# Final token sum of a mixture-of-experts block: groups of 256 tokens, all terms added in PSUM by TensorE

## The edit

A group is now 256 tokens, two neighbouring tokens on each partition: a load brings 4 KB and a store takes 1 KB for each partition. TensorE adds all terms of a group in one PSUM bank: four products of the identity with the loaded rows (256 columns each), four with the residual and four with the overflow part (64 output partitions, 128 columns each; the identity's and `pover`'s columns are picked with a stride of two, to put tokens 2p and 2p+1 on partition p). ScalarE copies the bank to SBUF. VectorE and GpSimd have no part in it. Loads of c_d wait for the store of the same group, ordered by the same SyncE queue.

```diff
@@ -230,10 +230,8 @@
         yS1 = xg
         y127 = z3T
 
-        cb = [big[:, 512 * k:512 * k + 512] for k in range(RC)]
-        csum2 = prob
-        acc, acc2, outS = (big[:, 512 * RC + P * RC * k:512 * RC + P * RC * (k + 1)]
-                           .rearrange("p (b d) -> p b d", d=P) for k in range(3))
+        cb = [big[:, 1024 * k:1024 * k + 1024].rearrange("p (a k d) -> p a k d", a=2, k=TOPK) for k in range(RC)]
+        outS = big[:, 8192:8192 + 256 * RC].rearrange("p (b w) -> p b w", w=2 * P)
 
 
         core = ctx.enter_context(nc.psum_tensor("core", [P, 4, 512], F32))
@@ -328,7 +326,7 @@
 
         s_cld, CLD = s_ids, 32 * (TILES0 // RING) + 16 * (E1 // (2 * RING))
         s_pot, s_poT = sem("s_pot"), sem("s_poT")
-        s_ov, s_acc, s_cs, s_fin = sem("s_ov"), sem("s_acc"), sem("s_cs"), sem("s_fin")
+        s_ov, s_fin = sem("s_ov"), sem("s_fin")
         s_out, OUT = s_yld, 16 * (E1 // RING)
 
         N_LOADS = 2 * 17 + 4
@@ -596,31 +594,25 @@
 
             for k in range(RING):
                 sp.wait_ge(s_ysc[k], SC + 16 * ((TILES0 + E1) // RING))
-            c_v4 = c_d.rearrange("(t k) d -> t k d", k=TOPK)
-
-            def load_c(i, k):
-                if positive(n := (i * RC + k) - RC + 1):
-                    sp.wait_ge(s_cs, n)
-                    sp.nop(nofuse=True)
-                sp.dma_start(cb[k].rearrange("p (k d) -> p k d", k=TOPK),
-                             c_v4[bass.ds((i * RC + k) * P, P), :, :]).then_inc(s_cld[k], 16)
-
-            def store_out(i, k):
-                sp.wait_ge(s_fin, i * RC + k + 1)
+            c_v4 = c_d.rearrange("(j p a k) d -> j p a k d", p=P, a=2, k=TOPK)
+            out_v = out.rearrange("(j p a) d -> j p (a d)", p=P, a=2)
+
+            def load_c(j):
+                sp.dma_start(cb[j % RC], c_v4[j]).then_inc(s_cld[j % RC], 16)
+
+            def store_out(j):
+                sp.wait_ge(s_fin, j + 1)
                 sp.nop(nofuse=True)
-                sp.dma_start(out[bass.ds((i * RC + k) * P, P), :], outS[:, k, :])\
-                    .then_inc(s_out[k], 16)
-
+                sp.dma_start(out_v[j], outS[:, j % RC, :]).then_inc(s_out[j % RC], 16)
+
+            for j in range(RC):
+                load_c(j)
+            for j in range(NPAIR):
+                store_out(j)
+                if j + RC < NPAIR:
+                    load_c(j + RC)
             for k in range(RC):
-                load_c(0, k)
-            for i in range(NB // RC - 1):
-                for k in range(RC):
-                    store_out(i, k)
-                    load_c(i + 1, k)
-            for k in range(RC):
-                store_out(NB // RC - 1, k)
-            for k in range(RC):
-                sp.wait_ge(s_out[k], OUT + 16 * (NB // RC))
+                sp.wait_ge(s_out[k], OUT + 16 * (NPAIR // RC))
             sp.wait_ge(s_c0, 16 * n_c)
 
 
@@ -1019,17 +1011,29 @@
 
             pe.wait_ge(s_y127d, 32)
 
-            def step_c(i, k):
-                u = Unit(0, i, RC, k)
-                q, b = k % 2, i * RC + k
-                if positive(n := u.count(1, -1)):
-                    pe.wait_ge(s_acc, n)
-                rows = slice(E1 * q, E1 * q + E1)
-                mm(bank[2 + q][:, 0:P], pover[rows, b - q:b - q + 2, :].rearrange("p b e -> p (b e)"),
-                   y127[rows, :], start=True, stop=True).then_inc(s_ov, 1)
-
-            for j in range(NB):
-                step_c(j // RC, j % RC)
+            def sums(j):
+                b = bank[j % 4]
+                if positive(n := j - 3):
+                    pe.wait_ge(s_fin, n)
+                pe.wait_ge(s_cld[j % RC], CLD + j // RC * 16 + 16)
+                for k in range(TOPK):
+                    mm(b[:, 0:2 * P], ident, cb[j % RC][:, :, k, :], start=(k == 0), stop=False,
+                       skip_group_check=True)
+                for a in range(2):
+                    for q in range(2):
+                        rows = slice(E1 * q, E1 * q + E1)
+                        mm(b[rows, a * P:a * P + P], ident[:, a::2], xres[:, 2 * j + q, :],
+                           start=False, stop=False, skip_group_check=True)
+                for a in range(2):
+                    for q in range(2):
+                        rows = slice(E1 * q, E1 * q + E1)
+                        last = mm(b[rows, a * P:a * P + P],
+                                  pover[rows, 2 * j:2 * j + 2, :].rearrange("p b e -> p (b e)")[:, a::2],
+                                  y127[rows, :], start=False, stop=True, skip_group_check=True)
+                last.then_inc(s_ov, 1)
+
+            for j in range(NPAIR):
+                sums(j)
 
 
 
@@ -1221,6 +1225,16 @@
             ring_rounds(act, E1, tile1, end1)
 
 
+            def total(j):
+                if positive(n := j // RC * 16):
+                    act.wait_ge(s_out[j % RC], OUT + n)
+                act.wait_ge(s_ov, j + 1)
+                af(outS[:, j % RC, :], bank[j % 4][:, 0:2 * P], ACT.Copy).then_inc(s_fin, 1)
+
+            for j in range(NPAIR):
+                total(j)
+
+
 
 
         @block.gpsimd
@@ -1396,20 +1410,6 @@
             pool.wait_ge(s_c0, 16 * (CROWS // (4 * P)))
             for j in range(E1):
                 scatter(Unit(TILES0, 0, RING, j), j % RING, c_d, xg1_i[j % LOADS][:, P:P + 1], yS1)
-
-
-            def step_c(i, k):
-                u = Unit(0, i, RC, k)
-                pool.wait_ge(s_cld[k], CLD + u.i * 16 + 16)
-                pool.nop(nofuse=True)
-                if positive(n := u.count(1, -1)):
-                    pool.wait_ge(s_fin, n)
-                    pool.nop(nofuse=True)
-                g_.tensor_tensor(csum2[:, k % 2, 0:256], cb[k][:, 0:256], cb[k][:, 256:512],
-                                 ALU.add).then_inc(s_cs, 1)
-
-            for j in range(NB):
-                step_c(j // RC, j % RC)
 
 
 
@@ -1997,25 +1997,6 @@
             ring_rounds(dve, E1, tile1, end1)
 
 
-            def step_c(i, k):
-                u = Unit(0, i, RC, k)
-                q = k % 2
-                dve.wait_ge(s_ov, u.count(1, 1))
-                v_.tensor_tensor(acc[:, k, :],
-                                 xres[:, bass.ds(i * RC + k, 1), :].rearrange("p o d -> p (o d)"),
-                                 bank[2 + q][:, 0:P], ALU.add).then_inc(s_acc, 1)
-                dve.wait_ge(s_cs, u.count(1, 1))
-                v_.tensor_tensor(acc2[:, k, :], csum2[:, q, 0:P], csum2[:, q, P:2 * P], ALU.add)
-                after()
-                if positive(n := i * 16):
-                    dve.wait_ge(s_out[k], OUT + n)
-                v_.tensor_tensor(outS[:, k, :], acc[:, k, :], acc2[:, k, :], ALU.add)\
-                    .then_inc(s_fin, 1)
-
-            for j in range(NB):
-                step_c(j // RC, j % RC)
-
-
 CST_WIDTH = 238 + 80 + 512 + 128 + 6
 CSTI_WIDTH = 256 + 8 + 8
 
```

## The computation

```python
def _L1_ffn_ref(hidden_states, router_w, w1, w2):
    E, K, I, CAP = 64, 4, 64, 128
    ...
    top_p, top_i = jax.lax.top_k(probs_all, K)
    ...
    buf = jnp.zeros((E, CAP, h)).at[expert_id, pos].set(perm_x)
    h1 = jnp.einsum('ech,ehf->ecf', buf, w1)
    g = jax.nn.silu(h1[..., :I]) * h1[..., I:]
    y = jnp.einsum('eci,eih->ech', g, w2)
    perm_y = y[expert_id, pos]
    out = jnp.zeros((T, h)).at[token_idx].add(perm_y * perm_probs[:, None])
...
x = x + _L1_ffn_ref(_layernorm(x, axis=-1), ...)
```

## Baseline

| | |
|---|---|
| time, median of 3 | 2292.82 us (2292.26 to 2299.28) |
| profiled execution, its own time | 2273.15 us |
| its span | 2271.4 us |
| mean granted TensorE clock | 0.952 |
| busy share PE, DVE, ACT, POOL | 91%, 76%, 73%, 68% |
| HBM read, written | 51.92 MB, 56.80 MB |

### One profiled run, no edit

One profiled execution on the slowest core, in us unless ns is written; L12 is line 12 of the kernel. 1 busy time (PEld: TensorE's weight loads), 2 busy tenths in 40 slices (PEclk: granted clock), 3 DMA queues, 4 the chain that ended last, 5 costly groups with the idle time before them and its releaser, 6 DMA issues. The chain is left out here.

```text
span 2271.4 us, 88487 instructions
## 1 busy us (share of the span) xinstructions
PE 2065.2 (91%) x32872; PEld 1764.9 (78%) x32872; DVE 1719.4 (76%) x5979; ACT 1662.6 (73%) x3618; POOL 1552.3 (68%) x2525
## 2 busy tenths in 40 slices
PE   6998999986996999999999999999999999984855
PEld 4777777765995888888888888888888888873633
DVE  4887787874654688888888888888888888875658
ACT  4665666654763798898889888888988988884510
POOL 1555565554663577888788877888888887865766
PEclk9999999997997999999999999999999999997975
DMA  7131111102210011111101101011100000000357
GB/s 132 42 63 48 36 51 39 21 11 64 72 52 8 24 42 46 33 41 40 38 27 36 36 25 36 22 35 48 35 8 6 7 7 7 5 3 8 97 176 234
DMA packets 112918, 99.99 MB, mean 44 GB/s; under 512 B 40778, under 2 KB 82798, under 8 KB 112494
## 3 DMA queue, kind: packets, MB, share of 16 engines
q1 hardware_dynamic: 95854, 78.57, 12.7%
q0 software_dynamic: 16640, 15.76, 2.4%
HBM read 51.92 MB, written 56.80 MB: 48 GB/s over the span
## 5 line engine op out<-in xcount | busy, mean ns | idle before, releaser
L1850 DVE TENSOR_REDUCE rdx<-core 128x16 f32<-128x1920 f32 (+1 forms) x128 | 284.6, 2224 | 99.3 <-PE core L819 99.3
L1332 POOL DMA_INDIRECT xs_d<-xpay,dest x256 | 278.4, 1088 | 85.5 <-issue 80.2
L1152 ACT ACTIVATE kbd<-core 128x1024 f32<-128x1024 f32 (+1 forms) x256 | 248.1, 1021 | 24.7 <-PE core L859 18.7
L1232 POOL TENSOR_SCALAR st_h<-st_h 128x1 f32<-128x1 f32 x192 | 44.6, 232 | 221.0 <-DVE st_h L1559 156.5
L819 PEld LDWEIGHTS core<-pTm,qT 32*128 32x128 f32 x4096 | 125.9, 186 | 57.3 <-issue 47.5
L1178 ACT ACT_TABLE_LOAD x128 | 164.2, 1283 | 2.3
L1132 ACT ACT_TABLE_LOAD x124 | 159.1, 1283 | 2.2
L1513 DVE TENSOR_REDUCE rdx<-core 128x8 f32<-128x960 f32 x128 | 141.7, 1147 | 13.9 <-PE core L662 12.4
L805 PE MATMUL pair<-zT,wq 128*128 128x128 f32 x1024 | 149.7, 290 | 1.8 <-ACT zT L1119 1.8
L852 PE MATMUL core<-qT,pTm 32*128 32x128 f32 (+1 forms) x4096 | 150.4, 284 | 0.0
L819 PE MATMUL core<-pTm,qT 32*128 32x128 f32 (+1 forms) x4096 | 149.8, 283 | 0.4 <-ACT pTm L1157 0.4
(11 more groups left out here) (271 smaller groups left out, 6662.1 us busy)
## 6 DMA issues: line engine op xcount, KB each, us to landing
c_d<-big SPq DMA_DIRECT2D x64, 256.0 KB, 2.5
big<-c_d SPq DMA_DIRECT2D x64, 256.0 KB
qT<-xs_d SPq DMA_DIRECT2D x72, 64.0 KB
xs_d<-big SPq DMA_DIRECT2D x8, 520.0 KB, 2.8
yb<-y_d SPq DMA_DIRECT2D x64, 64.0 KB, 1.8
xs_d<-xpay,dest POOLq DMA_INDIRECT x256, 2.3
big<-in_w SPq DMA_DIRECT2D x8, 512.0 KB, 3.8
out<-big SPq DMA_DIRECT2D x64, 64.0 KB
```

The lines of the kernel that those rows point to most:

```text
L1152: af(pTb[0:u.T, 2 * k:2 * k + 2, :], core[0:u.T, 2 * k:2 * k + 2, :], ACT.Exp, scale=SCALE).then_inc(s_pexp, 1)
L1332: g_.indirect_dma_start(out=xs1_d, out_offset=bass.IndirectOffsetOnAxis(ap=dest[:, v.bs, k:k + 1], axis=0), in_=xpay[:, v.bs, k, :], in_of ...
L1850: v_.tensor_reduce(nm_part[0], core[:, :, 0:4 * T].rearrange("p g (c t) -> p g c t", c=4), AX.X, ALU.max, negate=True).then_inc(s_part, 1)
```

## Measured

New time over old: 1.0115, so slower.

The changed kernel takes 2318.84 us (median of 6, 2313.53 to 2336.09) against 2294.98 us (median of 6, 2291.13 to 2299.28) of the kernel before: ratio 1.0115, 95% interval 1.0092 to 1.0138, slower by 21 to 32 us (the quotient of the two medians is 1.0104, within that interval). Forecast were 2312 us and 19 us more.

A forecast was written before the change was run, and what follows sets the result against it. TensorE was taken to bound the final sum: 86.4 us for 32 groups + 3 for the clock + 0.5 for the first piece = 89.9 us against 70.7 us, about 19 us added; forecast 2312 us, range 2302 to 2332 us.

The forecast's parts named there:

- TensorE becomes the limit, and the kernel gets slower: Final sum: TensorE takes over all of VectorE's and GpSimd's work and sets the pace; about 19 us added, chance of slower 0.89.
- A group of 2.7 us: TensorE in the final sum: 1.7 to 1.9 us for four wide products plus 0.9 us for eight narrow, per 256 tokens.
- two other outcomes that the prediction named: Final sum: overlapping products give 2.1 us a group, about 2291 us; narrow products not side by side give 3.5 us, near 2337 us.
- The clock's return costs 3 us: Start of TensorE's work in the final sum: the engine begins at 1.2 GHz after idling, which costs about 3 us more.
- The kernel before works 70.7 us: Final sum before the change: 64 steps of 1.10 us from the first c_d load's landing to VectorE's last addition, 70.7 us.
- The first piece of 4 KB per partition: First load of the final sum: twice as large, so it lands perhaps 0.5 us later.
- The end of the kernel stays as it is: After the last result of the final sum: the prediction had no term for this stretch.
- The transfers are a close second limit: Final sum before the change: DMA engines 90% busy at 277 GB/s, a close second limit behind VectorE's chain of waits.

## Looking back

### Why the prediction was right, and which of its terms were off

**TensorE becomes the limit, and the kernel gets slower.** Right. The forecast was 2312 us with 19 us more than before; measured were 2318.84 us and a ratio of 1.0115 (1.0092 to 1.0138). The main cause is TensorE's time for a group of 256 tokens: 3.10 us, where the additions of VectorE and GpSimd before took 2.26 us (1.13 us for 128 tokens). In the middle of the stage TensorE was busy for 60.00 of 60 us at full clock, and it waited for a load only once, the first. With the eight narrow products (the residual and the overflow part) taken out of each group, and all transfers kept, the stage went from 107.9 to 64.8 us. So the loss is TensorE's work, and neither the larger pieces nor loads that wait for stores. The prediction took GpSimd's additions as running beside VectorE's chain; the trace of the kernel before shows them as a part of it, though the sum does not change by that: GpSimd's addition starts 0.14 us after VectorE's last addition of a step has ended, as it waits for it, and takes 0.84 us, and VectorE's next last addition ends 0.15 us behind it, 1.13 us together.

**A group of 2.7 us.** The prediction put 1.7 to 1.9 us for the four products of 256 columns and 0.9 us for the eight narrow ones. This step was mis-sized: a group took 3.10 us, which is 13 us more over 32 groups and the largest error. The prediction took the columns nearly right and left out what it costs to change the shape of the tiles. Four identity products of 256 columns are eight records 0.216 us apart, 1.73 us; the residual and the overflow part are four pairs of records each, which do run side by side as forecast (the two of a pair start 0.006 us apart) and cost 0.44 us for four pairs. That makes 2.60 us. The other 0.50 us are the three changes in a group, from the full array to 128x64 tiles, to 64x64 tiles, and back: the last record before a change is followed after 0.31 us in place of 0.216 us for a wide one, and after 0.20 us in place of 0.10 us for a narrow one, and the first narrow pair after a change takes 0.05 us more, the first wide record 0.10 us more. One such price stood in the row that the prediction read: of the 0.95 us of the product of 512 columns, its first record took 0.43 us and its second, ahead of products of another tile shape, 0.52 us. With the products of two groups put in order by kind, so that three changes serve two groups, two groups took 5.70 us in place of 6.20 us and the stage 7.8 us less; the ratio to the kernel before was 1.0076 (1.0047 to 1.0104), an interval that overlaps that of the changed kernel, so it is the traces of the stage that tell the two apart. The Trainium skill, page "TensorEngine Tiling (Array Packing)", section "Tiling Modes", says the same in words: "Changing tiling mode (not just tile) drains the TensorE"; the traces agree, with about 0.17 us for each change. Neither of the two other outcomes that the prediction named came: a group did not fall to 2.1 us, as the eight wide records alone take 1.73 us and the narrow ones come on top, and it did not take 3.5 us, as the narrow ones run in pairs.

**The clock's return costs 3 us.** Nearly right: the first group took 5.07 us in place of 3.10 us, 2.0 us more. The granted clock was 0.50 for its first 4 us and 1.00 from then on.

**The kernel before works 70.7 us.** The prediction took the load at 2189.08 us for the first and began to count when it landed, at 2193.48 us. It was the third; the rows of the first had arrived before that, and the work lasted 73.2 us (GpSimd's first addition at 2190.94 us, the end of VectorE's last at 2264.16 us). This made the forecast 2.5 us too high. The first piece of 4 KB per partition let the work start 1.0 us later, against 0.5 us forecast.

**The end of the kernel stays as it is.** The prediction had no term for it, and by that put it at nothing. Wrong, by 4.9 us: 7.3 us from the last result to the end before, 2.3 us after. The prediction did not ask what filled these 7 us. It is GpSimd's closing drain, 8.80 us long, which begins with GpSimd's last addition and ends the kernel before; the change frees GpSimd at the start of the stage, so its drain is over about 101 us before the end. Keeping the additions on GpSimd and making only the transfers larger left the end at 7.3 us, and adding one addition of 0.39 us on GpSimd behind the changed kernel's last copy took the end from 2.3 to 8.7 us.

**The transfers are a close second limit.** Wrong, though it changed nothing in the sum. They were 90% busy at 277 GB/s in the kernel before, but larger pieces alone gave a ratio of 1.0000 (0.9982 to 1.0018) with the same 1.13 us for 128 tokens. These larger pieces can move at 380 GB/s, as the kernel without the narrow products showed; how fast the smaller pieces of the kernel before could move at most, no run shows. The high DMA share was no sign of a limit.

Together: +28.5 us of work, +1.0 us at the start, -4.9 us at the end, 24.6 us in the traces of this stage, against 19 us forecast. The errors are 2.7 for 3.10 us a group (+12.8), the load taken for the first (-2.5), the end (-4.9), the clock (-1.0), the start (+0.5), and about 0.5 us for ScalarE's last copy, which was not counted; they add up to +5.4 us, the difference between 19.2 and 24.6 us. That the forecast came so close is in part luck: errors of 8.4 us in one direction stood against 13.8 us in the other.

### What to carry to other kernels

Before a sum moves to TensorE, count its f32 columns at full clock and add a price for each change of tile shape: here 0.216 us for a record of 256 columns, two records for a product, and 0.17 us for a change; put products of equal shape next to each other. A high share of busy DMA engines is not yet a limit: ask which engine waits for a load. Look at what stands between the last result and the end of the span, as an engine that finishes earlier can shorten it without any work being saved.

### What the runs showed of the hardware that was not expected

GpSimd's closing drain took 8.80 us after additions in two kernels, 8.35 us after a single addition, and 14.8 to 15.8 us in the kernels where indirect scatters were its last work. Of these kernels, it set the end only of those in which GpSimd worked until the end.

VectorE's last addition of a step took 0.66 us beside an addition of GpSimd and 0.29 us where GpSimd had none running, as in the timeline of the kernel with only the transfers changed:

```profile
2205.20 0.29 DVE L2013 TENSOR_TENSOR big<-big 128x128 f32<-128x128 f32 x1
...
2205.96 0.66 DVE L2013 TENSOR_TENSOR big<-big 128x128 f32<-128x128 f32 x1
```

GpSimd's addition ran from 2205.63 to 2206.47 us there, and VectorE's ended 0.15 us after it. The Trainium skill, page "SBUF — State Buffer", section "SBUF: two separate sides", describes an exclusive lock that a VectorE operation with two SBUF inputs and a GpSimd operation that reads SBUF take in turn; the trace agrees, with 0.37 us more for the addition. Two steps of the kernel before show what part this has in its pace:

```profile
2259.35 0.66 DVE L2012 TENSOR_TENSOR big<-big 128x128 f32<-128x128 f32 x1
...
2260.15 0.84 POOL L1408 TENSOR_TENSOR prob<-big 128x256 f32<-128x256 f32 x1 [0.29 <-DVE big L2012]
...
2260.48 0.66 DVE L2012 TENSOR_TENSOR big<-big 128x128 f32<-128x128 f32 x1
```

GpSimd waits for VectorE's last addition (line 2012), and the next one of VectorE ends only after GpSimd's, so the two hold each other at 1.13 us for 128 tokens. Early in the stage, while GpSimd stood still for 1.27 us, VectorE began two of these additions 0.77 us apart (2192.62 and 2193.39 us). No run here took that wait away by itself, so what the kernel before would gain without it stays open.
